# A four-layer graph network on one core: the last layer's input rows made inside the masking loop, folded query weights, two marks ahead of a branch, one sum begun by groups

**Trace summary.** The page is one execution under the profiler, slowest core; times in us unless marked ns, Lnnn a source line. Parts: engine busy times, 40 slices in busy tenths (PEclk is TensorE's granted clock), DMA queues, the critical chain, the costliest instruction groups (busy, mean ns, idle before and its releaser), DMA issues.

```text
span 825.2 us, 8122 instructions
## 1 busy us (share of the span) xinstructions
PE 704.2 (85%) x2750; PEld 461.1 (56%) x2750; DVE 550.3 (67%) x1204; ACT 396.1 (48%) x623; POOL 21.5 (3%) x40
## 2 busy tenths in 40 slices
PE   3999989999977699998899399999992298874897
PEld 2746654578835348883544144444441277663697
DVE  6413439534457874003898998889997789978763
ACT  4481259400345514432889987840007578852000
POOL 1200000020000000000000000000003000000000
PEclk9999989999998799999999789999996599996899
DMA  8400000000000000000000100000002000000001
GB/s 322 164 1 0 18 9 1 0 26 23 29 17 0 0 2 1 1 1 0 1 0 0 46 0 0 1 0 1 1 0 80 1 0 1 1 0 1 0 17 53
DMA packets 13976, 16.94 MB, mean 21 GB/s; under 512 B 3962, under 2 KB 12578, under 8 KB 13932
## 3 DMA queue, kind: packets, MB, share of 16 engines
q1 hardware_dynamic: 13244, 16.00, 5.7%
q10 hardware_dynamic: 688, 0.39, 0.2%
HBM read 13.62 MB, written 2.77 MB: 20 GB/s over the span
## 4 chain that ended last, share of the span: by engine, by line
PE 59%; DVE 25%; ACT 12%; issue 3%; DMA 1%; DVEq 0%; ACTq 0%
PE ps L451 47%; ACT waste L938 4%; PE ps L778 4%; DVE xres L1598 3%; ACT waste L940 3%; PE ps L640 2%; DVE probs L1270 2%; DVE cand L1464 2%; PE ps L785 2%; PE ps L487 2%; DVE xres L1600 2%; DVE probs L1601 2%; DVE bn L1096 1%; DVE cand L1260 1%; DVE xres L1459 1%
## 5 line engine op out<-in xcount | busy, mean ns | idle before, releaser
L451 PE MATMUL ps<-h,gT 128*128 128x256 f32 (+3 forms) x484 | 112.7, 390 | 0.1
L1299 DVE SCALAR_TENSOR_TENSOR xres<-probs,stat 128x1354 f32<-128x1354 f32 x72 | 112.3, 1624 | 0.0
L451 PE MATMUL ps<-adjT,h 128*128 128x512 f32 (+3 forms) x264 | 104.2, 554 | 5.8 <-ACT probs L919 4.0
L451 PE MATMUL ps<-wide,adjT 128*128 128x512 f32 (+3 forms) x242 | 106.4, 595 | 0.0
L451 PEld LDWEIGHTS ps<-h,gT 128*128 128x128 f32 (+3 forms) x484 | 91.8, 193 | 15.0 <-ACT gT L981 0.4
L451 PEld LDWEIGHTS ps<-adjT,h 128*128 128x128 f32 (+1 forms) x264 | 50.4, 193 | 55.9 <-issue 42.0
L451 PEld LDWEIGHTS ps<-wide,adjT 128*128 128x128 f32 (+3 forms) x242 | 45.5, 188 | 59.9 <-issue 59.9
L938 ACT ACTIVATE waste<-probs,stat 128x1354 bf16<-128x1354 f32 (+1 forms) x38 | 54.2, 1425 | 32.5 <-DVE stat L1295 31.5
L640 PE MATMUL ps<-ident,probs 128*128 128x128 f32 (+3 forms) x242 | 32.8, 290 | 29.8 <-DVE stat L1603 28.8
L451 PE MATMUL ps<-wb,hT 128*128 128x256 f32 (+5 forms) x176 | 46.2, 422 | 10.5 <-DVE hT L1118 9.6
L451 PE MATMUL ps<-wb,y 128*128 128x512 f32 (+1 forms) x88 | 41.7, 616 | 15.1 <-ACT wide L1006 13.5
(11 more groups left out here) (243 smaller groups left out, 1084.9 us busy)
## 6 DMA issues: line engine op xcount, KB each, us to landing
probs<-in_adj SPq DMA_DIRECT2D x10, 677.0 KB, 15.3
wb<-in_L_gnn_U SPq DMA_DIRECT2D x6, 256.0 KB, 2.8
x_rows<-xres SPq DMA_DIRECT2D x10, 128.0 KB
wide<-x_rows SPq DMA_DIRECT2D x1, 1280.0 KB
out_rows<-xres SPq DMA_DIRECT2D x10, 128.0 KB
xres<-in_x SPq DMA_DIRECT2D x2, 512.0 KB, 5.5
probs<-in_adj SPq DMA_DIRECT2D x1, 391.4 KB
wb<-in_L_gnn_weight ACTq DMA_DIRECT2D x1, 256.0 KB, 4.4
```

Source lines behind the costliest of these rows:

```text
L451: last = pe.matmul(dst, lhsT, rhs, start=(k == 0), stop=(k == len(pairs) - 1))
L1299: V.scalar_tensor_tensor(dumps[t % 2], probs[:, t, :], limit[:, t:t + 1], probs[:, t, :], ALU.is_ge, ALU.mult, accum_out=S["mass"][:, t:t ...
```

**Starting point.**

| | us |
|---|---|
| median of 3 runs | 828.37 (826.17 to 828.52) |
| the profiled execution, its own time | 827.02 |
| its span, first to last instruction | 825.2 |
| PE busy | 704.2 (85%) |
| DVE busy | 550.3 (67%) |
| ACT busy | 396.1 (48%) |
| mean granted TensorE clock | 0.937 |

**Task.**

```python
h = relu(layernorm(x));  x = x + L0(h, adj)          # two adjacency sums, one weight
h = relu(layernorm(x));  x = x + L1(h, adj)          # attention over adj's nonzeros, gates from adj @ h
h = relu(layernorm(x));  x = x + L2(h, adj)
h = relu(layernorm(x));  x = x + L3(h, adj)
# L2, X = h, S = adj + I, Rf and Rb its row- and column-normalized forms
for s in range(2):
    Q = Xa @ W1; K = Xa @ W3; logits = Q @ W2 @ K.T
    A = softmax(logits with only the largest entries that hold 0.9 of the mass)
    Xf, Xb, Xa = Rf @ Xf, Rb @ Xb, A @ Xa
    Z += Xf @ U1[s] + Xb @ U2[s] + Xa @ U3[s]
L2 = layernorm(X + Z) * gamma + beta
# L3, a_norm = d (adj + I) d with d = rowsum ** -0.5
L3 = relu((a_norm @ x) @ W.T + b)
```

**Modification.**

**What it does.** (1) In layer 1 the first of the six sums is made by `first_sums` in three pieces, one after each group's turning, in bank 0. (2) The product W1 W2 is made once, in the output loop of layer 1 (two transposes, two small products, two DVE copies), as `w12`; `project` gives Q W2 at once, rounded by ACT and split by DVE as K is. The `qT` copies and the W2 products are gone in both steps. The wait for all `mix` moves from ahead of slice 0 to ahead of the third turning. (3) `show_threshold` is called inside the last shared pass, ahead of its wait for ACT, and ACT's two marks stand ahead of the weight copy and the root. (4) `masked_ready` is told by the multiply, not by the reciprocal. (5) The input rows are made by PARTS (tiles 0-3, 4-7, 8-9, 10), with the norm inside DVE's two instructions; tiles 0 to 3 fall in `keep`'s iterations 6 and 7. The relu goes to `y`; the first part is turned between the last two products. (6) In the last stage ACT copies turned rows (`take_turned`) and makes the high part (`take_high`); DVE makes the low part alone.

```diff
-        V3_BANKS = (0, 1, 2, 3, 0, 1, 2, 3, 0, 1, 0)
+        V3_BANKS = (0, 1, 2, 3, 5, 6, 0, 1, 2, 3, 5)
+        PARTS = (range(0, 4), range(4, 8), range(8, NT - 1), range(NT - 1, NT))
+        ROOTS = [(1, PARTS[0]), (2, PARTS[0]), (1, PARTS[1]), (1, PARTS[2]), (2, PARTS[1]), (1, PARTS[3]), (2, PARTS[2]),
+                 (2, PARTS[3])]
...
+            pe.wait_ge(l0_taken, NT)
+            first_sums(0)
             left_scores(1)
             layer1_rows(GROUPS[1])
             pe.wait_ge(left_ready, 1)
             turn_rows(1, 2, h1)
+            first_sums(1)
             left_scores(2)
             layer1_rows(GROUPS[2])
-
-            pe.wait_ge(l0_taken, NT)
+            first_sums(2).then_inc(sums_made, 1)
...
-                for w, b in ((w13[:, :, 0:A], Q_BANKS[g]), (w13[:, :, A:3 * A], K_BANKS[g])):
+                for w, b in ((w12, Q_BANKS[g]), (w13[:, :, A:3 * A], K_BANKS[g])):
...
             def logits(step):
-                for k, (s, n) in enumerate(SLICES):
-                    pe.wait_ge(qk_taken, 9 * step + 2 * k + 1)
-                    product(bank(Q_BANKS[k], 2 * A, n), [(w2s[:], qT[:, s:s + n])]).then_inc(qk_made, 1)
-                pe.wait_ge(qk_taken, 9 * step + 9)
+                pe.wait_ge(qk_taken, 6 * step + 6)
...
+                    if step == 1 and t == NT - 2:
+                        turn_rows(3, 0, y)
...
-            pe.wait_ge(mix_ready, NT)
-            pe.wait_ge(l2_in, 16 * 5)
+            pe.wait_ge(w12_ready, 1)
             turn_rows(2, 1)
             pe.wait_ge(hT_ready, 14)
             project(0)
             pe.wait_ge(hT_ready, 16)
             project(1)
+            pe.wait_ge(mix_ready, NT)
             turn_rows(2, 2)
...
-                    if 4 <= t < 8:
-                        pe.wait_ge(v3_taken, t - 3)
-                    if t == NT - 1:
-                        pe.wait_ge(v3_taken, t - 1)
+                    if t >= 6:
+                        pe.wait_ge(v3_taken, t - 5)
...
+                if n == 1 + len(SEARCH):
+                    show_threshold()
                 dve.wait_ge(share_ready, n + 1)
...
                 with dve.If(any_row(ch, S["open"]) > 0):
+                    dve.wait_ge(other_ready, 2)
                     dig(1)
...
+                    ch.link(V.scalar_tensor_tensor(y[0:r, t, :], y[0:r, t, :], S["mean"][0:r, col], rowv[0:r, 0, :],
+                                                   ALU.subtract, ALU.mult))
+                    ch.link(V.scalar_tensor_tensor(x3[0:r, t, :], y[0:r, t, :], S["rstd"][0:r, col], x3[0:r, t, :],
+                                                   ALU.mult, ALU.add))
+                    part_stats(x3[0:r, t, :], t)
...
+            for k in range(NT):
+                keep(k)
+                if k >= 2:
+                    add_attended(k - 2)
+                if k == 6:
+                    dve.wait_ge(vec_in, 48)
+                    dve.wait_ge(x2_biased, NT)
+                    finish_part(1, PARTS[0])
+                    layer3_input(PARTS[0][0:2])
+                if k == 7:
+                    layer3_input(PARTS[0][2:4])
+                if k == 8:
+                    finish_part(2, PARTS[0])
+            finish_part(1, PARTS[1])
+            layer3_input(PARTS[1][0:2])
+            add_attended(NT - 2)
+            layer3_input(PARTS[1][2:4])
+            finish_part(1, PARTS[2])
+            finish_part(2, PARTS[1])
+            add_attended(NT - 1)
+            layer3_input(PARTS[2])
+            finish_part(1, PARTS[3])
+            layer3_input(PARTS[3])
+            finish_part(2, PARTS[2])
+            finish_part(2, PARTS[3])
             dve.wait_ge(dnode_ready, 1)
+            layer3_low(PARTS[0])
+            layer3_low(PARTS[1])
+            layer3_low(GROUPS[2])
```

More of the change, by code:

```diff
@@ L569, in _, with first_sums @@
             turn_rows(1, 1, h1)
+            def first_sums(g):
+                s, n = SLICES[0]
+                for jt in GROUPS[g]:
+                    last = pe.matmul(bank(0, P, n), h1[0:rows(jt), jt, 0:P], adjT[0:rows(jt), jt, s:s + n],
+                                     start=(jt == 0), stop=(jt == NT - 1))
+                return last
+            pe.wait_ge(l0_taken, NT)
+            first_sums(0)
             left_scores(1)
@@ L582, in _ @@
                     pe.wait_ge(left_ready, 3)
-                for c in range(C):
+                for c in range(0 if k else 1, C):
                     sums_turned((0, 4, 6)[k] + c, h1, c, k).then_inc(sums_made, 1)
@@ L598, in _ @@
                 product(bank(it % 4, rows(it), D + 1), adj_pairs(it, hh1, lhs=probs, n=D + 1)).then_inc(xa_made, 1)
+                if it == 1:
+                    pe.wait_ge(l2_in, 16 * 5)
+                    pe.wait_ge(xb_taken, NT)
+                    for c in range(C):
+                        last = pe.transpose(bank(6, A, P, c * P), w13[:, c, 0:A], ident[:])
+                    last.then_inc(w1_turned, 1)
+                if it == 3:
+                    pe.wait_ge(w1T_ready, 1)
+                    for c in range(C):
+                        last = product(bank(7, P, 2 * A, 2 * A * c), [(w1T[:, c, :], w2s[:])])
+                    last.then_inc(w12_made, 1)
                 if it == 7:
-                    pe.wait_ge(xb_taken, NT)
                     turn_rows(2, 0)
@@ L836, in norm_apply, with root_of, apply_to, take_turned @@
                                                  bias=S["shift"][0:r, t:t + 1], scale=S["rstd"][0:r, t:t + 1]), done)
+            def root_of(tiles):
+                some = slice(tiles[0], tiles[-1] + 1)
+                act.wait_ge(scale_ready, ch.counts[std_ready] + 1)
+                ch.tell(nc.scalar.activation(S["std"][:, some], S["var"][:, some], ACT.Sqrt, bias=cols[:, 10:11]),
+                        std_ready)
+            def apply_to(tiles):
+                act.wait_ge(rstd_ready, ROOTS.index((2, tiles)) + 1 + 3 * len(GROUPS))
+                for t in tiles:
+                    r = rows(t)
+                    ch.tell(nc.scalar.activation(y[0:r, t, :], x3[0:r, t, :], ACT.Relu, bias=S["shift"][0:r, t:t + 1],
+                                                 scale=S["rstd"][0:r, t:t + 1]), h_ready)
+            def take_turned(g):
+                q, w = SLICES[g]
+                for c in range(C):
+                    act.wait_ge(rows_turned, 18 + g * C + c + 1)
+                    ch.tell(nc.scalar.copy(hT[:, c, q:q + w], ps[:, turn_bank(3, g, c), 0:w]), hT_ready)
+            def take_high(tiles):
+                for t in tiles:
+                    r = rows(t)
+                    act.wait_ge(v3_made, t + 1)
+                    ch.tell(nc.scalar.activation(v_high[0:r, t, :], ps[0:r, V3_BANKS[t], 0:D], ACT.Copy,
+                                                 scale=S["dnode"][0:r, t:t + 1]), v_high_ready)
             def norm_rows(g, *args, **kwargs):
@@ L1614, in add_attended, with finish_part @@
                                                ALU.mult, ALU.add), ax_added)
-                stats_of(row, t, finish=(t == NT - 1))
+                part_stats(row, t)
+            def finish_part(kind, part):
+                some = slice(part[0], part[-1] + 1)
+                dve.wait_ge(std_ready, 3 * len(GROUPS) + ROOTS.index((kind, part)) + 1)
+                recip = V.reciprocal(S["rstd"][:, some], S["std"][:, some])
+                if kind == 1:
+                    ch.tell(recip, rstd_ready)
+                else:
+                    ch.link(recip)
+                    ch.tell(V.scalar_tensor_tensor(S["shift"][:, some], S["mean"][:, some], -1.0, S["rstd"][:, some],
+                                                   ALU.mult, ALU.mult), rstd_ready)
             project_out(0)
@@ L1632, in _ @@
             settle_search()
-            show_threshold()
             def layer3_input(tiles):
@@ L1661, in _, with split_low @@
[L1661 to L1679 removed]
+            def split_low(tiles):
+                for t in tiles:
+                    r = rows(t)
+                    dve.wait_ge(adj_high_ready, t + 1)
+                    ch.tell(V.tensor_tensor(adj_low[0:r, t, :], adjT[0:r, t, :], adj_high[0:r, t, :], ALU.subtract),
+                            adj_low_ready)
@@ L1680, in _ @@
+            layer3_low(GROUPS[2])
+            split_low(range(NT))
             for t in range(NT):
```

139 lines of the change are left out of this document (63 added, 76 removed).

**Outcome.** Change in run time: -3.3%.

The median fell from 827.59 us (826.17 to 828.52) to **799.89 us** (798.58 to 800.94), a ratio of 0.9666 with a 95% interval of 0.9644 to 0.9688; these are medians of four executions of each kernel. The profiled execution of the changed kernel, the fastest of its four, took 798.58 with a span of 796.7, and its mean granted TensorE clock was 0.956 after 0.937. The forecast was 802.0 in a range of 797 to 809. The sum made it 26.1 us; the span lost 28.5.

A forecast was written before the change was run, and what follows sets the result against it. The chain ending last was TensorE 59%, VectorE 25%, ScalarE 12%, with gains in series: 6.9 + 0 + 2.8 + 3.2 + 13.2 = 26.1 us, from 827.0 to 800.9, so a median of 802; range 797 to 809.

The forecast's parts named there:

- D: Step 2, folded query weights: first logits start at 386.5 instead of 389.28; gain 2.8 us, 2.5 to 3.0.
- E: ScalarE's marks ahead of the branch: first count starts at 640.80 instead of 644.06; gain 3.2 us, 2.9 to 3.3.
- A: Layer 1, first sum by groups: products fill TensorE's waits and the clock stays full; gain 6.9 us, 4.1 to 7.5.
- B: Step 1, folded query weights: shorter chain offset by weights' work and a clock fall; 0 us, bounds -0.7 and +2.1.
- the rival of the held clock: Step 1, ahead of slice 1: TensorE's clock stays full over the joined wait; +2.1 us, 800 us in all; chance 0.15.
- the rival of the idle marks: Marks ahead of the branch gain nothing, as the branch's pause grows or ScalarE sees the threshold late; 805 us; chance 0.05.
- F: Masking loop and tail together: loop longer by 6.7 us, tail shorter by 19.85; gain 13.2 us, 8 to 15.
- The loop's -6.7: Masking loop: four input tiles add 6.4 us, earlier `masked_ready` gives 0.2, half-clock waits cost some 0.5.
- so it stays 1.60: One `layer3_input` tile on VectorE keeps its 1.60 us, with fused instructions taken as like that of 0.425 us.
- 6.4 of inputs moved forward: Tail: first listed source of its 19.85 us gain, input tiles moved into masking loop iterations 6 and 7.
- The rival by which ScalarE becomes the tail's bound: Tail: ScalarE's copies and roots hold VectorE; costs 5 us and a part of the loop, 807 us; chance 0.2.
- No branch was opened: Step 1: rival that changed last bits in the logits open the search's branch, giving 907 us; chance 0.02.

The follow-up runs named there:

- the filler: Changed kernel plus three products that nothing reads, in TensorE's wait ahead of slice 1's projection in step 1; median 798.04 us, ratio 0.9643 to the kernel before.

**Why the prediction held, point by point.**

The span gained 2.4 us more than the sum. Of these, 1.07 are the clock in the neighbour sums of one execution, 0.8 are D's pace, and 0.7 are the stretch of the search with E.

**A** (6.9): the stretch gave 7.08, with no gap over 0.24 us between the second turning and the sums and 1.00 granted, as listed. Undoing it costs 5.4 to 5.8; the remaining 1.3 is the half clock that lasted longer in the one profile of the kernel before.

**B** (0): 0.25 in the profile shown. The clock fell as forecast, so the rival of the held clock falls. The chain gave what was forecast: from slice 1's projection to the logits it took 11.95 us unfolded and 9.17 folded with the clock held, 2.78 for 2.8. The weights' own work cost 1.05 us on the path (62.91 us from the loop to that projection, 61.86 unfolded), not 0.7. The clock then took 1.5 to 3.0. So B lies between +0.25 and -1.26 in the seven profiles, in four of them below the lower bound of -0.7. That the profile shown came out at the forecast's 0 is luck of one execution. With the clock held (the filler) the stretch is 72.09 for 73.81, so the rival was worth 1.7, by the 2.1 forecast.

**D** (2.8): 3.6. The step that missed is "Three projections of 8 records end at 375.12 + 10.18 = 385.30 before and after, as Q of 128 columns is as many records as Q of 64". The number of records was right, but the pace was not: five switches of width went, 0.83 us. The chain behind them gave the other 2.79.

**E** (3.2): 3.3 between undone and done, 3.5 from cast to count; the rival of the idle marks falls. The stretch as a whole gave 3.9, and 0.4 to 0.6 of that is outside the edit.

**F** (13.2): 13.1, but the sum is better than its reasons. The tail's steps came as listed: product 9 is there 7.5 us after the last turned weights (forecast 7.2), product 10 is added at 14.3 (14.4), the low parts begin at 22.2 (21.9), the last products at 30.2 (29.7). The loop's -6.7 came out as -6.2, with two iterations of 11.41 and 11.19 us. The tile was mis-sized: 1.72, not "so it stays 1.60", because its fused instructions take a scalar per row; four such tiles with their part's finish cost 7.15 (90.03 less 82.88), by the 6.4 forecast. The rest of the loop is 0.9 shorter than before (82.88 for 83.81), where 0.3 more was forecast. So two errors cancel in part. The first item in the list of where the tail's gain comes from, "6.4 of inputs moved forward", is no gain: moved forward they cost the loop 7.15 and saved the tail 5.67. Of the other items, ScalarE's high parts are worth 3.4, and its copies up to 7.6 more with the waits that they bring in the order tried. The remaining 2.0 of F's 13.1 were not taken apart. The rival by which ScalarE becomes the tail's bound falls as a price (the tail is 30.2), though a wait of 1.75 for its root is there.

**The rest.** The 1.07 between the steps was not forecast. The neighbour sums took 20.86 to 21.96 us in the eleven profiles without filler there, behind a wait of 4.03 to 4.09, so the 1.07 lies within what differs from execution to execution and belongs to no edit. No branch was opened.

**What to carry to other kernels.**

Undo each part alone: a change can be right in its total while the part that it is named for costs time. Moving work of the bounding engine to an earlier place on the same engine gives only the waits that it fills, and here it opened one of 2.5 us. Moving work to another engine gave 3.4 us for the high parts and up to 7.6 more for the copies. A stretch behind an idle gap has to be read in several profiles: one alone made B look even, where four of seven show a loss. Price a new gap ahead of TensorE with what stands behind it, and where it can't be filled with real work, work that nobody reads may pay, as long as the idle time left behind it is short (1.3 to 1.5 us in the runs that gained, 3.2 in the one that did not).

**What was not expected of the hardware.**

- Alternating stationary tiles of 64 and 128 columns cost 0.17 us at each switch, beside a pace of 0.43 us for records of one width.
- A fused VectorE instruction (`scalar_tensor_tensor`) of 256 columns takes 0.42 us with a constant and 0.48 with a scalar per row.
- The same idle gap costs differently from run to run: behind 3.9 us of waiting eight records took 5.2 to 6.7 us (3.70 at 1.00), behind 4.1 us the neighbour sums 20.9 to 22.0 (19.16 filled). A profiled execution carries 1 to 3 us of this, more than several of the terms above are off by.
